# Turning the attention output with transposing DMA transfers instead of TensorE in the last stage of an adaLN transformer block

## The edit

The tile `a_in` is now split in token order, on the same engines as before: ScalarE writes `a_hi` and VectorE writes `a_lo`, both float16, from SBUF. SyncE then issues two transposing transfers, `a_hi` to `aT_hi` and `a_lo` to `aT_lo`, 128x512 float16 each. They are issued once the split is done and once the projection of the tile before has read the buffers. TensorE's four transposes and their PSUM round trip are gone; its projection waits for both transfers. In SyncE's queue the load of the attention output of tile t+3 and the store of tile t-3 now stand behind these transfers of tile t+2. In the opening of the stage the load of the second tile of attention output moves ahead of the vectors, and the first tile's transfers stand behind them. All other transposes stay on TensorE.

```diff
+        a_hi = m.sb("a_hi", [P, D], F16)
+        a_lo = m.sb("a_lo", [P, D], F16)
...
                 def load_a(t, t4):
                     u = t4 % 2
-                    need(sp, a_turned, t - 1)
+                    need(sp, a_low, t - 1)
                     sp.dma_start(a_in[u][:, :], a_tiles[t]).then_inc(fa_in[u], 16)
+
+                def turn_a(t):
+                    if has(t, -1):
+                        hold(sp, w_ready, t, sp_held)
+                    hold(sp, a_low, t + 1, sp_held)
+                    for src, dst in ((a_hi, aT_hi), (a_lo, aT_lo)):
+                        sp.dma_start_transpose(dst[:, :, :], src[:, :]).then_inc(a_turned, 16)
...
                 def first():
                     load_a(0, 0)
+                    load_a(1, 1)
                     load(0, 0)
                     sp.dma_start(bo[:, :], io["bo"].unsqueeze(0).to_broadcast([P, D])).then_inc(bo_in, 16)
                     load_vector(2, "ga")
                     load_vector(4, "cb")
                     load_vector(3, "sb")
-                    load_a(1, 1)
+                    turn_a(0)
                     load(1, 1)
                     load_vector(5, "gb")
                     load_a(2, 2)
+                    turn_a(1)
 
                 def slot(t, t4, b1, b2, b_z):
                     if has(t, 2):
                         load(t + 2, t4 + 2)
+                    if has(t, 2):
+                        turn_a(t + 2)
                     if has(t, 3):
                         load_a(t + 3, t4 + 3)
...
-                def low_of_a(t):
-                    ve.wait_ge(a_hi, t + 1)
-                    ve.scalar_tensor_tensor(out=aT_lo[:, :, :], in0=ps_w[:, :].rearrange("p (c n) -> p c n", n=P), scalar=O_UP,
-                                            in1=aT_hi[:, :, :], op0=ALU.mult, op1=ALU.subtract).then_inc(a_lo, 1)
+                def low_of_a(t, t4):
+                    ve.wait_ge(a_high, t + 1)
+                    ve.scalar_tensor_tensor(out=a_lo[:, :], in0=a_in[t4 % 2][:, :], scalar=O_UP, in1=a_hi[:, :], op0=ALU.mult,
+                                            op1=ALU.subtract).then_inc(a_low, 1)
...
                 def first():
-                    low_of_a(0)
+                    low_of_a(0, 0)
+                    low_of_a(1, 1)
                     take_attention(0)
-                    low_of_a(1)
...
-                def high_of_a(t):
-                    act.wait_ge(a_turned, t + 1)
-                    need(act, w_ready, t)
-                    act.activation(aT_hi[:, :, :], ps_w[:, :].rearrange("p (c n) -> p c n", n=P), ACT.Copy, scale=O_UP)\
-                       .then_inc(a_hi, 1)
+                def high_of_a(t, t4):
+                    act.wait_ge(fa_in[t4 % 2], in_turn(t, t4))
+                    need(act, a_turned, t * 32)
+                    act.activation(a_hi[:, :], a_in[t4 % 2][:, :], ACT.Copy, scale=O_UP).then_inc(a_high, 1)
...
-                def turn_a(t, t4):
-                    u = t4 % 2
-                    pe.wait_ge(fa_in[u], in_turn(t, t4))
+                def attention_out(t):
+                    pe.wait_ge(a_turned, t * 32 + 32)
                     need(pe, y_done, t)
-                    for c in range(KC):
-                        last = pe.transpose(ps_w[:, c * P:(c + 1) * P], a_in[u][:, c * P:(c + 1) * P], con["ident"][:, :])
-                    last.then_inc(a_turned, 1)
-
-                def attention_out(t):
-                    pe.wait_ge(a_lo, t + 1)
...
                     gate_up(t, 1)
-                    if has(t, 2):
-                        turn_a(t + 2, t4 + 2)
                     gate_up(t, 2)
...
                 def first():
-                    turn_a(0, 0)
                     attention_out(0)
-                    turn_a(1, 1)
```

More of the change, by code:

```diff
@@ L1333, in feed_forward @@
         ps_u = [m.ps(f"f_u{k}", [P, 512]) for k in range(2)]
-        ve_held, pool_held = (con["held"][e] for e in ("ve", "pool"))
+        ve_held, pool_held, sp_held = (con["held"][e] for e in ("ve", "pool", "sp"))
         vec_in = {k: keep.sem(f"{k}_in") for k in ("ga", "sb", "cb", "gb")}
@@ L1338, in feed_forward @@
         fx_in, fa_in = keep.sems("fx_in", 2), keep.sems("fa_in", 2)
-        a_turned, a_hi, a_lo = keep.sem("a_turned"), keep.sem("a_hi"), keep.sem("a_lo")
+        a_turned, a_high, a_low = keep.sem("a_turned"), keep.sem("a_high"), keep.sem("a_low")
         w_ready, y_done, ga_done, x2_done = keep.sem("w_ready"), keep.sem("y_done"), keep.sem("ga_done"), keep.sem("x2_done")
@@ L1570, in slot @@
                     if has(t, 2):
-                        low_of_a(t + 2)
+                        low_of_a(t + 2, t4 + 2)
                     if has(t, 1):
@@ L1692, in slot @@
                     if has(t, 2):
-                        high_of_a(t + 2)
+                        high_of_a(t + 2, t4 + 2)
                     gate(t, 2)
                 def first():
-                    high_of_a(0)
-                    high_of_a(1)
+                    high_of_a(0, 0)
+                    high_of_a(1, 1)
                 def last():
```

## What the kernel has to compute

```python
def reference(...):
    x = L0_attn_x
    mod = (_silu(L0_c) @ L0_wmod).reshape(L0_c.shape[0], 6, 1, -1)
    sa, ca, ga, sb, cb, gb = (mod[:, 0], mod[:, 1], mod[:, 2], mod[:, 3], mod[:, 4], mod[:, 5])
    ...
    h = _layernorm(x, axis=-1) * (1 + ca) + sa
    x = x + ga * _L0_attn_ref(h, ...)      # ends in out @ Wo.T + bo
    h = _layernorm(x, axis=-1) * (1 + cb) + sb
    x = x + gb * _L0_ffn_ref(h, ...)       # gate, up: 512 -> 1408; down: 1408 -> 512
    return x
```

## Baseline

| | |
|---|---|
| device time, median of 3 runs | 3565.45 us (3561.45 to 3566.11) |
| profiled execution: its own time, its span | 3534.74 us, 3532.8 us |
| busy over the span: PE, DVE, POOL, ACT | 90%, 76%, 43%, 29% |
| busy in 2500 to 2600 us: PE, DVE, POOL, ACT | 100.00, 90.75, 46.50, 16.37 us of 100 |
| granted TensorE clock in 2500 to 2600 us | 1.00 of full speed |
| share of the DMA engines, GB/s in 2500 to 2600 us | 0.10, 31 GB/s |
| waits of PE above the listing's limit in 1900 to 3400 us | none |

### Its profile

How to read it: one execution, slowest core, us unless ns; L and a number is a source line. 1 busy time by engine, 2 the same in 40 slices (tenths; PEclk the granted TensorE clock), 3 DMA queues, 4 the chain that set the end, 5 groups by cost and what they waited for, 6 DMA issues and landing times. The chain is left out here.

```text
span 3532.8 us, 51268 instructions
## 1 busy us (share of the span) xinstructions
PE 3195.4 (90%) x16656; PEld 1485.3 (42%) x16656; DVE 2696.1 (76%) x3990; ACT 1032.0 (29%) x1454; POOL 1512.4 (43%) x1311
## 2 busy tenths in 40 slices
PE   5999999025999999999959999999999999999998
PEld 1555544011333333333324555555555555555554
DVE  4677775894666666666628899898998999989985
ACT  1333323001666666666621111111111111111111
POOL 0323332003555555555424444444444444444442
PEclk8999999556999999999979999999999999999999
DMA  5566564301322222232220101000001000010100
GB/s 191 170 202 179 189 200 146 115 0 47 84 79 79 79 79 79 79 82 81 73 82 24 31 30 33 30 27 33 30 30 33 27 33 30 30 33 27 33 21 15
DMA packets 194397, 252.71 MB, mean 72 GB/s; under 512 B 58580, under 2 KB 114260, under 8 KB 193492
## 3 DMA queue, kind: packets, MB, share of 16 engines
q1 hardware_dynamic: 177944, 245.07, 22.6%
q0 software_dynamic: 16384, 6.76, 1.0%
HBM read 154.68 MB, written 97.04 MB: 71 GB/s over the span
## 5 line engine op out<-in xcount | busy, mean ns | idle before, releaser
L1049 DVE TENSOR_REDUCE top<-ps_max 128x1 f32<-128x1024 f32 x384 | 463.3, 1222 | 232.3 <-PE ps_max L1194 229.4
L1137 ACT ACTIVATE p<-ps_exp,p_bias 128x820 f32<-128x820 f32 x512 | 482.9, 943 | 368.0 <-PE ps_exp L1232 362.4
L1243 PE MATMUL ps_out<-p,v_tok 128*33 128x410 f32 x2048 | 403.6, 515 | 0.0
L1013 POOL DMA_INDIRECT o_d<-o_rows,chosen x256 | 248.9, 972 | 342.9 <-DVE o_rows L1084 273.5
L1674 ACT ACTIVATE silu<-f_g 128x512 f32<-128x512 f32 (+1 forms) x192 | 107.8, 562 | 799.5 <-PE f_u L1743 799.5
L1232 PE MATMUL ps_exp<-q_exp,k_exp 98*128 98x410 f16 x1024 | 268.2, 344 | 43.6 <-ACT p L1137 43.6
L1743 PE MATMUL f_g<-gu,xT_lo 128*128 128x512 f16 (+1 forms) x768 | 278.7, 363 | 0.0
L1741 PE MATMUL f_g<-gu,xT_hi 128*128 128x512 f16 (+1 forms) x768 | 278.6, 363 | 0.0
L1742 PE MATMUL f_g<-gu,xT_hi 128*128 128x512 f16 (+1 forms) x768 | 278.5, 363 | 0.0
L994 POOL DMA_INDIRECT q_sel<-q_d,chosen x256 | 243.9, 953 | 79.6 <-issue 62.6
L1741 PE MATMUL f_u<-gu,xT_hi 128*128 128x512 f16 (+1 forms) x768 | 277.9, 362 | 0.0
(11 more groups left out here) (211 smaller groups left out, 6452.2 us busy)
## 6 DMA issues: line engine op xcount, KB each, us to landing
k_max<-k_d SPq DMA_DIRECT2D x192, 128.0 KB, 2.9
k_exp<-k_d SPq DMA_DIRECT2D x192, 128.0 KB, 2.5
v_d<-v SPq DMA_DIRECT2D x16, 1056.0 KB, 7.4
v_tok<-v_d SPq DMA_DIRECT2D x64, 264.0 KB
x<-in_x SPq DMA_DIRECT2D x16, 1024.0 KB, 6.2
q_d<-q SPq DMA_DIRECT2D x16, 1024.0 KB, 6.0
o_d<-zeros SPq DMA_DIRECT2D x16, 1024.0 KB, 8.1
a_in<-o_d SPq DMA_DIRECT2D x64, 256.0 KB, 2.6
```

The costliest lines, as they stand in the source:

```text
L1013: pool.indirect_dma_start(o_rows, bass.IndirectOffsetOnAxis(ap=con["chosen"][0:n, t, h:h + 1], axis=0), o_rows_of[u][0:n, t, :], None).the ...
L1049: ve.tensor_reduce(top[:, t, half:half + 1], ps[:, :, :].rearrange("p a n -> p (a n)"), AX.X, ALU.max, negate=True).then_inc(max_done, 1)
L1137: act.activation(p32[k % PB][:, :, :], ps_exp[:, :, 0:NQ], ACT.Exp, bias=con["p_bias"][:, 0:1], scale=scale).then_inc(p_done, 1)
L1243: last = pe.matmul(ps_out[at:at + VCOLS, 0:NQ], v_tok[u][:, t, :], p32[k % PB][:, s, :], start=k == 0, stop=k == STEPS - 1)
```

## A guess before measuring

The prediction took TensorE to bound the last stage: 3565.45 us, minus 27.5 for the removed transposes, plus 5 for the opening, gives 3543 us, range 3526 to 3572.

## Measured

The kernel now needs 0.57% more time.

The change made the kernel slower: 3586.01 us (median of 5 runs, 3583.87 to 3587.07) against 3566.11 us (median of 5, 3561.45 to 3569.18), a ratio of 1.0057 with a 95% interval of 1.0042 to 1.0071, or about 20 us.

A forecast was written before the change was run, and what follows sets the result against it.

The forecast's parts named there:

- TensorE sets the pace, and what leaves it leaves the time: Last stage: TensorE, busy 100 of 100 us, sets the time; work removed there shortens it unless another engine becomes the limit.
- Four transposes cost 0.43 us per tile, 27.5 us in all: Last stage: the transposes' block, from 2499.20 to the next matmul at 2499.63, costs 0.43 us; 64 tiles give 27.5 us.
- the slack of `xT_lo`: Each slot: VectorE writes xT_lo 0.76 us before gate begins; this shrinks to about 0.33 us, so most gain stays.
- ScalarE and VectorE keep the same two passes per tile: Split in each slot: both engines keep the same two passes; VectorE must keep up with a slot 0.43 us shorter.
- The transposing transfers arrive in time: Each slot: two transfers have 9.8 us before the projection; even at 4 us each, one behind the other, they arrive in time.
- strongest way to the other side: Each slot: transfers at 6 us each delay the projection 2.2 us, 141 us in all, about 3684 us; slower had chance 0.22.
- The opening costs 5 us: Opening of the last stage: transfer latency is exposed once, about 5 us, by two landings.

## Review

### Why the prediction was wrong

The forecast was 3543 us, 23 us faster; the kernel became 20 us slower. The main cause is that the change moved VectorE's low-half pass from a PSUM input to a second SBUF input at a place where GpSimd is working. Reading SBUF twice, the pass took 1.62 us instead of 0.68 us, and held up GpSimd's 1408-wide product, which took 3.04 us instead of 2.59 us. With that one operand of the changed kernel put back to PSUM, and all its transfers kept, both went back to 0.68 and 2.59 us, the distance from tile to tile fell from 26.20 to 25.80 us, and the kernel took 0.9981 times the time of the kernel before (0.9972 to 0.9991) instead of 1.0057 times. (The bank it read held other numbers than the attention output; the work was the same.)

Point by point:

- **TensorE sets the pace, and what leaves it leaves the time.** TensorE did set the pace before the change, though only about half of what left it left the time (next point). After the change it no longer did. The changed kernel's chain of waits in one slot (start, us, what) shows the round that sets the pace:

```profile
2514.21 0.61 ACT silu L1686
...
2515.45 1.02 DVE a_lo L1497
...
2517.55 1.86 DVE q_scale L1398
...
2528.25 0.61 DVE xT_lo L1492
2528.91 0.66 PE f_t L1758 x4
...
2540.04 0.23 PE f_u L1748
2540.29 0.60 ACT silu L1686
```

  VectorE starts the second part of the hidden tile behind `silu`, runs through `a_lo`, `q_scale` and the rest to `xT_lo`, TensorE then turns and computes the first two parts of gate and up, and `silu` of the second part starts the next round, 26.08 us later. TensorE now loses time at two places of every slot, from 2500 to 2800 us on average: 0.28 us ahead of the hidden tile's transposes at 2528.91, which wait for `xT_lo`, and 0.29 us ahead of gate's third part, which waits for `hid`. The four transposes of the attention output had stood between the second and the third part, outside this round. So once this round set the pace, their removal was worth nothing: with the low half read from SBUF the tiles stood 26.18 us apart with TensorE's transposes in the kernel and 26.20 us apart without them.
- **Four transposes cost 0.43 us per tile, 27.5 us in all.** Their cost on TensorE was read rightly; the worth of removing them was not. With the transposes left out of the kernel before, and nothing else moved, the distance fell from 26.00 to 25.79 us: 13 us in 63 distances, and a whole kernel 16 us faster. The forecast had looked at the slack of `xT_lo` (0.76 us) and overlooked a shorter one: VectorE finished the first part of the hidden tile at 2499.32 us, and gate's third part, which needs that tile's bank free, started at 2499.63 us, right behind the transposes. Without them it has to wait: it then started 0.19 us late on average, which is about what was lost of the 0.43 us in the middle of the stage, where the tiles came 0.25 us closer. The slack of `xT_lo` was misread too. The first work of TensorE that waits for it is not gate at 2514.55 us but the four transposes of the hidden tile at 2514.12 us, which write the PSUM bank that `xT_lo` is made from, so the slack was 0.33 us and not 0.76 us. Both waits, in the kernel before:

```profile
2498.64 0.68 DVE L1524 SCALAR_TENSOR_TENSOR hid<-f_u,silu 128x512 f32<-128x512 f32 x1
...
2514.12 0.60 PE L1753 MATMUL f_t<-ident,q_xq 128*128 128x128 f32 x4
```

- **ScalarE and VectorE keep the same two passes per tile.** This is the step that turned the sign: it took the low-half pass to cost what it had cost. Number, size and engine of the passes were the same, but not where they read. In the kernel before the pass had one input in PSUM, overlapped the same GpSimd instruction and took 0.68 us; now it took 1.62 us on average, and ended 0.54 to 0.55 us after the GpSimd instruction that it met in every slot from 2000 to 3380 us, whether it lasted 1.47 or 1.79 us. It cost 25 us of the 63 distances (1650.4 us in the changed kernel, 1625.3 us with the operand back in PSUM). The kernel before with only this operand moved to SBUF, and no transposing transfer, shows the same durations and was 1.0044 times as long (1.0028 to 1.0061). That the overlap is the cause, and not two SBUF inputs as such, is shown by the same pass at a place where GpSimd is idle: 0.69 us. (As a remedy it failed: the pass had stood in a wait of VectorE and now lay open in the round, and the kernel took 1.0088 times the time of the kernel before, 1.0072 to 1.0105.) The Trainium skill, page "SBUF — State Buffer", section "Who interferes with whom", says that a VectorE instruction with two SBUF inputs contends with a GpSimd instruction that reads SBUF, that the ports the two share are an exclusive lock, and that the order of issue decides which of them blocks. The trace agrees in both directions: the pass waited for the GpSimd instruction that was running, and the next one, the product, which started 0.6 us before the pass ended, took 0.45 us longer than before.
- **The transposing transfers arrive in time.** Right. They landed 2.4 and 2.5 us after issue, and the second was issued 1.3 us after the split was done: 3.8 us in all, while the projection started 9.2 us after the split was done (2516.92 to 2526.10 us), where the forecast had 9.8 us. The changed kernel without them in the slots was no faster: it took 1.0062 times the time of the kernel before (1.0045 to 1.0079). The forecast's strongest way to the other side, transfers of 6 us each, was the wrong one.
- **The opening costs 5 us.** It cost 6.4 us, near the forecast by luck: a good half of it came from waiting behind the vectors, which the forecast had not counted. The first tile's transfers were issued at 1842.75 and 1844.32 us, behind 3 MB of vectors, and TensorE started at 1851.98 us, some 8 us after the second issue. Issued ahead of the vectors they let TensorE start 2.5 us after it, and the first transpose of x came 3.4 us earlier; 3.0 us of the 6.4 us remained, and what they are made of was not taken apart.

In sum, for the last stage in the profiled executions: 13.2 us gained by the transposes left out, 0.5 us lost between that kernel and the one with the transfers and the operand in PSUM, 25.1 us lost by the SBUF operand, 6.4 us lost in the opening and 1.5 us at the end, which makes 20.3 us slower. Why the end is 1.5 us longer was not looked into.

### What to carry to other kernels

Before moving an operand of a VectorE pass from PSUM to SBUF, look at what GpSimd does in the timeline at that moment: the same pass on the same engine took 1.62 us instead of 0.68 us here, and held up GpSimd too. When TensorE is busy for all of a stretch, find the next-longest round through the other engines before pricing what leaves TensorE, and see whether the removed work lies on that round; list every semaphore that the instruction right behind it waits for, with its slack. The transposing transfers themselves cost nothing in the slots here, where 9.2 us were ready for their 3.8 us; in the opening, behind three transfers of 1 MB, they cost 3.4 us.

### What the runs showed of the hardware

In the overlap VectorE's pass did not run at a lower speed but looks held until GpSimd's instruction was over: it lasted 1.47 to 1.79 us in the slots from 2000 us on, by how early it had started, and ended 0.54 to 0.55 us after that instruction each time. In the first slot, where GpSimd was idle, the same pass of the same kernel took 0.68 us:

```profile
1888.89 0.68 DVE L1497 SCALAR_TENSOR_TENSOR a_lo<-a_in,a_hi 128x512 f16<-128x512 f32 x1
```

A transposing transfer of 128x512 float16 from SBUF to SBUF landed 2.4 to 2.5 us after its issue, no later than a plain load of 256 KB (2.9 us), and its issue occupied SyncE's queue for 1.19 to 1.26 us against 0.33 to 0.43 us for a plain one. Behind 3 MB of other transfers the second one's issue took 3.40 us and its landing 7.7 us; a plain load in the opening of the kernel before, issued at 1813.94 us, had an issue of 3.30 us too. The loads and stores of the stage landed later after the change (out: 2.0 to 2.9 us, x: 2.6 to 3.6 us), but they did so in the kernel without transposing transfers too (2.9 and 3.5 us), so it is not the transposing that slowed them. The new order in SyncE's queue brings the three issues of a slot together: they lie within 1.1 us in the kernel without the transfers (2514.60 to 2515.64 us) and were spread over 18 us before (2499.97 to 2518.36 us). That this is why they land later was not tested.
